# Two convolution layers in one pass: group statistics and the first layer's block moved ahead in each step

**Trace summary.** How to read it: one execution, slowest core, us unless ns; L and a number is a source line. 1 busy time by engine, 2 the same in 40 slices (tenths; PEclk the granted TensorE clock), 3 DMA queues, 4 the chain that set the end, 5 groups by cost and what they waited for, 6 DMA issues and landing times.

```text
span 3970.4 us, 157537 instructions
## 1 busy us (share of the span) xinstructions
PE 3413.9 (86%) x52480; PEld 2013.2 (51%) x52480; DVE 2823.5 (71%) x6633; ACT 2594.2 (65%) x4164; POOL 2519.7 (63%) x1737
## 2 busy tenths in 40 slices
PE   3888888888988889888888888898888898888998
PEld 2455555555545555545555545555455555555554
DVE  6776777677767767777777767777777777677773
ACT  2756766667657676676675666766766766667674
POOL 1656666657666576665675756766766667567676
PEclk8899999898999989999999989999999999899998
DMA  5566666666666666666666566666666656666664
GB/s 136 123 140 152 142 138 151 142 151 139 142 143 143 145 141 143 143 146 143 154 143 139 136 142 153 143 143 144 150 143 155 139 129 151 143 152 144 144 137 85
DMA packets 1406109, 563.24 MB, mean 142 GB/s; under 512 B 1306242, under 2 KB 1380834, under 8 KB 1405410
## 3 DMA queue, kind: packets, MB, share of 16 engines
q1 hardware_dynamic: 1368546, 452.92, 51.8%
q0 software_dynamic: 36864, 100.71, 9.6%
HBM read 304.99 MB, written 248.41 MB: 139 GB/s over the span
## 4 chain that ended last, share of the span: by engine, by line
PE 48%; issue 16%; POOL 14%; DVE 8%; ACT 7%; SPq 2%; POOLq 2%; DVEq 2%; ACTq 1%; DMA 1%
PE ps_l L841 17%; PE ps_l L863 17%; PE ps_l L872 9%; POOL HL L471 7%; ACT N L508 5%; PE ps_l L858 4%; DVE BN L681 4%; POOL HL L476 4%; POOL U L461 3%; ACT HL L543 2%; SPq L301 1%; POOL out_dram L448 1%; DVE X L752 1%; DVE X L762 1%; POOLq L252 1%
## 5 line engine op out<-in xcount | busy, mean ns | idle before, releaser
L508 ACT ACTIVATE N<-X,COEF 128x256 f32 (+1 forms) x3072 | 1551.5, 587 | 359.6 <-DVE COEF L726 249.6
L841 PE MATMUL ps_l<-U,MY 64*64 64x252 f32 (+1 forms) x18432 | 1306.9, 409 | 502.8 <-POOL U L461 251.5
L471 POOL TENSOR_TENSOR HL<-N,HL 64x1024 f16<-64x1024 f32 x384 | 816.7, 2127 | 1068.2 <-ACT HL L543 1015.4
L863 PE MATMUL ps_l<-HL,HK 128*64 128x488 f16 (+3 forms) x10752 | 1331.4, 389 | 0.0
L752 DVE SCALAR_TENSOR_TENSOR X<-ps_l,X 64x512 f32 (+3 forms) x1152 | 793.1, 688 | 578.1 <-PE ps_l L841 551.9
L841 PEld LDWEIGHTS ps_l<-U,MY 64*64 64x64 f32 x18432 | 792.7, 143 | 736.9 <-issue 543.0
L681 DVE BATCH_NORM_STATS2 BN<-X 128x6 f32 (+1 forms) x3072 | 1037.1, 410 | 13.9 <-DMA X<-in_x_dram 13.7
L863 PEld LDWEIGHTS ps_l<-HL,HK 128*64 128x64 f16 x10752 | 637.5, 115 | 507.3 <-issue 82.3
L762 DVE SCALAR_TENSOR_TENSOR X<-ps_l,C,X 128x512 f32 (+1 forms) x768 | 575.1, 749 | 416.5 <-PE ps_l L872 395.6
L476 POOL TENSOR_TENSOR HL<-N,H 64x1024 f16<-64x1024 f32 x384 | 817.5, 2129 | 54.3
L872 PE MATMUL ps_l<-HL,HK 64*64 64x252 f16 (+3 forms) x21504 | 730.1, 272 | 0.1
(11 more groups left out here) (77 smaller groups left out, 418.3 us busy)
## 6 DMA issues: line engine op xcount, KB each, us to landing
X<-in_x_dram SPq DMA_DIRECT2D x1536, 128.0 KB, 3.2
out_dram<-X SPq DMA_DIRECT2D x768, 128.0 KB, 4.4
out_dram<-X POOLq DMA_DIRECT2D x768, 128.0 KB, 3.9
HK<-hankel_scratch SPq DMA_DIRECT2D x192, 469.0 KB, 6.6
hankel_scratch<-STAGE SPq DMA_DIRECT2D x32, 1407.0 KB
HM<-shift_scratch SPq DMA_DIRECT2D x192, 48.0 KB, 2.8
C<-l_coef_scratch SPq DMA_DIRECT2D x96, 2.0 KB, 3.4
C<-l_coef_scratch SPq DMA_DIRECT2D x96, 8.0 KB
```

The lines of the kernel that those rows point to most:

```text
L471: pool.tensor_tensor(part(HL[OWN[1 - r], k % 3, r, :], 0), part(N1[OWN[r], :], 0), part(HL[OWN[r], k % 3, r, :], 0), ALU.subtract).then_in ...
L508: act.activation(dst, src[:, :, i, :], IDENT, scale=COEF[kind][rows, h, i:i + 1], bias=COEF[kind][rows, h, NI + i:NI + i + 1]).then_inc(do ...
L841: ins = pe.matmul(ps[OWN[o], images, x0:x1], w, v[:, images, x0 + j - R0:x1 + j - R0], start=t == 0, stop=t == K0 - 1)
L863: pe.matmul(ps[OWN[o], :, x0:x1], rows_l1(k, c, ALL, n), images_l1(k, c, ALL, o)[:, :, x0 + n - R:x1 + n - R], start=False, stop=False)
```

**Timings so far.**

| what | value |
|---|---|
| median of 3 runs | 3966.62 us (3962.72 to 3970.89) |
| the profiled execution: its own time, its span | 3972.06 us, 3970.4 us |
| granted TensorE clock, mean | 0.925 |
| PE (TensorE matmul) busy | 3413.9 us, 86% |
| DVE (VectorE) busy | 2823.5 us, 71% |
| ACT (ScalarE) busy | 2594.2 us, 65% |
| POOL (GpSimd) busy | 2519.7 us, 63% |

**Computes.**

```python
x = x + L0_conv(_gn(x), offset)        # shift by whole pixels, then a 3x3 Gaussian per 8 channels
x = x + L1_conv(_gn(x), w77, b77, ...) # 7x7 + 5x3 + 3x5 + two separable filters + bias, per channel

def _gn(v, G=32, eps=1e-5):
    g = v.reshape(B_, G, C_ // G, H_, W_)
    m = jnp.mean(g, axis=(2, 3, 4), keepdims=True)
    s = jnp.var(g, axis=(2, 3, 4), keepdims=True)
    return ((g - m) / jnp.sqrt(s + eps)).reshape(v.shape)
```

**Patch.** Four things move; no operation is added or left out.

- ScalarE takes N0 of block k+1 before N1 and HL of block k-4 in each step.
- GpSimd's step is copy into U0, store, low parts, where it was low parts, store, copy into U0. Two semaphore counts follow that order.
- TensorE's small sums matmul of channel c == 2 stands before that channel's second layer and no longer behind it.
- VectorE does variances right behind residual 0; in ends1 steps the first-layer statistics of block k+4 come in two halves, with shifts between them.

```diff
...
                 pool.wait_ge(n0_ready, nth((g * PERIOD + k + 1) * NI))
                 if live(g, k - 2):
                     pool.wait_ge(l0_done, nth(2 * (g * PERIOD + k - 1)))
-                if live(g, k - LAG):
-                    pool.wait_ge(l1_ready, nth((g * PERIOD + k - LAG + 1) * L1_OPS))
+                if live(g, k - LAG - 1):
+                    pool.wait_ge(l1_ready, nth((g * PERIOD + k - LAG) * L1_OPS))
                 pool.tensor_copy(U0[:, k % 2, :].rearrange("p (n x) -> p n x", x=W), frame(at)).then_inc(u0_ready, 1)
 
             def low_l1(g, k):
 
                 n = g * PERIOD + k
-                pool.wait_ge(u0_ready, nth(n + LAG if live(g, k + LAG - 1) else NBLOCKS))
+                pool.wait_ge(u0_ready, nth(n + LAG + 1 if live(g, k + LAG) else NBLOCKS))
                 for r in range(2):
                     if r > 0:
                         pool.wait_ge(l1_ready, nth(n * L1_OPS + r))
...
                 nonlocal slot
                 slot = slots(pool, g)
                 for k in ks:
+                    if live(g, k + 1):
+                        displace(g, k + 1)
+                    if live(g, k - LAG - 1):
+                        store(g, k - LAG - 1)
                     if live(g, k - LAG + 1):
                         low_l1(g, k - LAG + 1)
-                    if live(g, k - LAG - 1):
-                        store(g, k - LAG - 1)
-                    if live(g, k + 1):
-                        displace(g, k + 1)
 
             displace(0, 0)
             blocks(pool, steps, LAG + 1)
...
                 nonlocal s3
                 s3 = slots(act, g)
                 for k in ks:
+                    if live(g, k + 1):
+                        normalise_l0(g, k + 1)
                     if live(g, k - LAG + 1):
                         normalise_l1(g, k - LAG + 1)
-                    if live(g, k + 1):
-                        normalise_l0(g, k + 1)
                     if live(g, k - 1) and (k - 1) % NQ == NQ - 1:
                         root(g, k - 1, 1)
                     if live(g, k + 4) and (k + 4) % NQ == NQ - 1:
...
                 ins.then_inc(tables_ready, 1)
                 dve.nop().then_inc(prologue_done, 1)
 
-            def statistics(g, k, kind):
-
-                if kind == 0:
+            def statistics(g, k, kind, first=0, last=NI):
+
+                if first > 0:
+                    pass
+                elif kind == 0:
                     dve.wait_ge(x_loaded[k % PERIOD], nth(2 * DMAS * (g + k // PERIOD + 1)))
                 else:
                     dve.wait_ge(x1_ready, nth(2 * X1_OPS * (g * PERIOD + k + 1)))
                 src = xblock(s3, g, k).rearrange("p (c i x) -> p c i x", c=BC, i=NI)
-                for i in range(NI):
+                for i in range(first, last):
                     ins = dve.bn_stats(BN[kind][:, i, k % NQ, :], src[:, :, i, :])
-                ins.then_inc(bn_done[kind], 1)
+                if last == NI:
+                    ins.then_inc(bn_done[kind], 1)
 
             def links(unit, kind, n):
 
...
                     if live(g, new):
                         residual(g, new, 0)
                     if ends0:
+                        variances(g, k + 4, 0)
                         if live(g, k - 1):
                             statistics(g, k - 1, 1)
+                    elif ends1:
+                        variances(g, k - 1, 1)
+                        if live(g, k + 4):
+                            statistics(g, k + 4, 0, 0, NI // 2)
+                        shifts(g, k - 1, 1)
+                        if live(g, k + 4):
+                            statistics(g, k + 4, 0, NI // 2, NI)
                     elif live(g, k + 4):
                         statistics(g, k + 4, 0)
                     if live(g, new):
                         residual(g, new, 1)
-                    if ends0:
-                        variances(g, k + 4, 0)
-                    if ends1:
-                        variances(g, k - 1, 1)
                     if live(g, k + 1) and (k + 1) % PERIOD < NQ:
                         l0_matrix(g + (k + 1) // PERIOD, (k + 1) % PERIOD)
                     if live(g, k):
...
                         residual(g, new, 2)
                     if ends0:
                         shifts(g, k + 4, 0)
-                    if ends1:
-                        shifts(g, k - 1, 1)
                     if isinstance(g, int) and g + k == 0:
                         l1_tables()
 
...
                     for c in range(BC):
                         for t in range(K0):
                             first_layer(g, k, c, t)
-                        second_layer(g, k - LAG, c)
-                        for t in range(K):
-                            second_layer_low(g, k - LAG, c, t)
                         if c == 2 and live(g, k - 1) and (k - 1) % NQ == NQ - 1:
                             sums(g, k - 1, 1)
                         if c == 2 and live(g, k + 4) and (k + 4) % NQ == NQ - 1:
                             sums(g, k + 4, 0)
+                        second_layer(g, k - LAG, c)
+                        for t in range(K):
+                            second_layer_low(g, k - LAG, c, t)
 
             sums(0, NQ - 1, 0)
             blocks(pe, steps, LAG)
...
```

**Predicted.** TensorE was taken to bound the kernel: 5.7 us per unit saved (wait 4.1, slow matmuls about 1.6) against 3.9 us of new costs left 1.8 of 62.0 us, some 110 us in all; predicted 3860 us, 3755 to 3975.

**Effect.** The edit cost 5.7% of the run time.

The changed kernel takes 4192.55 us (median of 4 runs, 4189.13 to 4199.71) against 3968.76 us before: 1.0568 times as long, 95% interval 1.0548 to 1.0588. The profiled execution has a span of 4187.4 us, 217.0 us more than before, and a mean granted clock of 0.898 against 0.925.

A forecast was written before the change was run, and what follows sets the result against it.

The forecast's parts named there:

- the wait of the first layer for the displaced copy U0: TensorE waits once per unit for GpSimd's copy into U0; the change was to remove this, 4.1 us per unit.
- another 1.6 us per unit of slow matmuls: TensorE's first batch after the U0 wait runs at the lower clock; about 1.6 us per unit can go.
- waits of the second layer for the low parts: GpSimd's residual, store and low parts loop, 16 to 17 us per step; the second layer waits a little for HL.
- about 3 us per unit in the step behind the first-layer statistics: Behind ends0, N1 waits for N0 and its coefficients: about 3 us per unit, half hidden at the hardware loop's end.
- the term for VectorE: In ends1 steps, VectorE's sums, shifts and a two-input operation held by GpSimd delay evacuation: 1 to 2 us.
- The path to a slower kernel that the prediction told: GpSimd's low parts hold VectorE's operations in every ending step; 7 us per unit lost, about 4050 us; slower 0.14.

**Why the prediction was wrong.**

The main cause of the slowdown: the change lets GpSimd's subtractions for the low f16 parts run at the very time when VectorE computes the variances, and two of VectorE's tiny operations, a 128x8 multiply with both inputs in SBUF and a 128x8 add of the constant EPS from SBUF to SBUF, are each held until a GpSimd subtraction of 2.1 us ends. They take 938 and 1997 ns on average instead of 167 ns, the evacuation of PSUM behind them (VectorE adds the finished chunk to X and so frees the PSUM that the next matmuls write) comes late, and TensorE waits for it: 475.6 us in all, 67.5 us before. With nothing changed but the operands of three small operations, so that they read PSUM, the changed kernel took 3795.37 us instead of 4192.55 us, and that wait fell to 119.3 us. That is shown, and the same edit on the kernel before was worth 12 us only, so it isn't a gain of the edit by itself. Without the holding the change is the gain it was meant to be: 3795.37 us against 3968.44 us before.

The Trainium skill, page "SBUF — State Buffer", section "Who interferes with whom", says that a VectorE instruction with two SBUF inputs, or one in a two-port mode, which a tensor_scalar can enter if its operands meet that mode's conditions, contends with GpSimd for a shared pair of ports, and that whichever issues first has the pair for its whole instruction while the other is blocked. By that rule a VectorE instruction with at most one SBUF input, outside those modes, does not wait, and the trace agrees: with an operand in PSUM the multiply took 167 ns and the add of EPS 166 ns beside running subtractions, where the SBUF forms took 938 and 1997 ns.

Point by point:

- The prediction said that the wait of the first layer for the displaced copy U0 would go, some 4.1 us per unit (there are 64 in the run). Right: 251.5 us became 8.7 us.
- It counted another 1.6 us per unit of slow matmuls as saved. Wrong: in a stretch of 160 us of the changed kernel each of the five waits for the evacuation (2.96 to 4.36 us) was followed by a first batch of 2.82 to 3.05 us instead of 1.45 us; behind one of 3.42 us the granted clock was 0.50 (1.2 GHz). TensorE's busy time rose by 106.8 us, from 3413.9 to 3520.7 us: 1.7 us per unit lost.
- It feared waits of the second layer for the low parts, since they now follow the store, and about 3 us per unit in the step behind the first-layer statistics, where normalising for the second layer comes later, half of it hidden. Right in kind, too large: TensorE's waits for the low parts were 35.0 us in all, 0.5 us per unit.
- The step that failed is the term for VectorE: 1 to 2 us per unit for evacuation that comes late behind sums, shifts and one held operation, in the steps that end the second-layer statistics, one step in three. Measured were two waits per unit, in both kinds of steps that end statistics, 3.7 us each: 475.6 / 64 = 7.4 us per unit, 6.4 us more than before. Two operations are held in each of these steps, one after the other, for 0.77 + 1.83 us on average (938 and 1997 ns, less 167 ns); without the holding 0.9 us of each wait was left. The prediction had read the holding off a multiply with two inputs, and did not count the add of EPS, which has one.
- The path to a slower kernel that the prediction told, low parts falling on row sums, variances and shifts in every ending step, was what happened, at 4193 us against the 4050 us named there; slower was given a chance of 0.14. Its 7 us of lost waits per unit came close (6.4 us more for the evacuation, 0.4 us more for the low parts); its time fell short mainly since it still counted 1.6 us of slow matmuls as saved, where they came out 1.7 us slower. The row sums were hardly held: their first operation takes 235 ns, 557 ns before.

Why the two halves are worse together than apart: VectorE's and TensorE's moves alone took 3882.43 us, ScalarE's and GpSimd's order alone 3996.96 us, both together 4192.55 us. Each half by itself removed the wait for U0 (9.0 us left in both), the one since the coefficients come sooner, the other since the copy no longer stands behind the low parts; the second half had nothing left to gain there. Alone they gain 86 us and lose 29 us, together they lose 224 us; of the 281 us between that and the sum of the two, 243 us is this one wait, which each half gains and both together gain once. The costs did add up: the waits for the evacuation grew by 130 us with the first half, by 256 us with the second and by 408 us with both. With the new order of ScalarE and GpSimd alone the add of EPS was held (1833 ns) and the multiply hardly (263 ns), and the waits for the evacuation were 323.7 us; with the sums moved up as well, both were held (1997 and 938 ns) and it was 475.6 us. In the steps shown, a wait of 1.78 us (ScalarE's and GpSimd's order alone) was followed by a batch of 1.72 us at a granted clock of 1.00, and one of 2.96 us (both halves) by a batch of 2.82 us at 0.58; how much of the 195.6 us between these two kernels the clock makes was not measured by itself.

**What to carry to other kernels.**

When work moves on GpSimd, look at which of VectorE's operations it will run beside, however small they are: a 0.17 us operation on a 128x8 tile took 2 us when its operands lay in SBUF, and in a chain that others wait for that counts in full. One operand in PSUM took the holding away without a change of order. Two remedies for one wait don't add up, so time each alone before taking both.

**What the runs showed of the hardware.**

- In the changed kernel a 128x8 float32 operation from SBUF to SBUF with a scalar (max, then add) took 171 ns where no GpSimd subtraction ran and 2044 ns in the median; from PSUM to SBUF, in the changed kernel with PSUM operands, it took 166 ns on average, beside a subtraction or not. In the step shown the held operation ends 0.02 to 0.04 us behind the GpSimd instruction that was running, in the pause before the next one. GpSimd's copy of 1.9 us held a multiply in the same way when VectorE's and TensorE's moves were made alone.
- The reciprocal, also from SBUF to SBUF, shows no hold. In the kernel before, with the three operations reading PSUM, 61 of its 128 start well inside a running subtraction, and all 128 take 202 to 205 ns. In this step the two subtractions run until 2051.21, and the reciprocal is done at 2050.38:

```profile
2046.81 4.40 POOL L476 TENSOR_TENSOR HL<-N,H 64x1024 f16<-64x1024 f32 x2
...
2050.18 0.20 DVE L719 RECIPROCAL MOM<-MOM 128x8 f32<-128x8 f32 x1
```

- In the changed kernel TensorE's granted clock was 0.50 (1.2 GHz) over 3 us behind 3.42 us of idleness, and 0.56 over the next 3 us; behind 1.33 us of idleness, in the changed kernel with PSUM operands, the next batch took 1.72 us and the clock was 1.00 (2.4 GHz):

```profile
2015.78:2017.40 1.62, 1.62 (x24) 1.11 (x24) 0.64 (x1) 1.07 (x3) 0.31 (x1) 1.00 0.00 0
```
